# Opening a selective scan with another projection first, and spreading idle products over a wait: an eight-core kernel of four chained image blocks

## The chip, the cores and the metric

The kernel runs on the 8 cores of one Trainium2 chip. Each core computes 2 of the 16 images by the same program, and no core waits for another, so the time of a run is that of its slowest core. The metric is device time in microseconds (us). A change of under 2% is about what a measurement of this kernel cannot tell from none.

## What is computed

Four blocks follow one another on a tensor of 16 x 32 x 32 x 96: a focal modulation block, a gated convolution block, a selective scan, and windowed attention with a perceptron. The change touches the end of the second block and the start of the third. The third, cut to what matters:

```python
xs = _cross_scan(xc)                                   # 4 directions, l = 1024
x_dbl = jnp.einsum('bkdl,kcd->bkcl', xs, x_proj_weight)
dts, Bs, Cs = jnp.split(x_dbl, [R_RANK, R_RANK + N_STATE], axis=2)     # 12, 16, 16
dts = jnp.einsum('bkrl,kdr->bkdl', dts, dt_projs_weight)
dts = jax.nn.softplus(dts + dt_projs_bias[None, :, :, None])
A = -jnp.exp(A_logs).reshape(K_DIRS, d, N_STATE)
# _selective_scan, along l:
dA = jnp.exp(dt_t[..., None] * A)
dBx = (dt_t * x_t)[..., None] * B_t[:, :, None, :]
h = dA * h_prev + dBx
y = jnp.einsum('bkdn,bkn->bkd', h, C_t)
```

The end of the second block is `z = gelu(g) * concat([i, c])`, `out = z @ fc2_w.T + fc2_b`, and the shortcut.

## The kernel before

The order of the work is written out by hand: every engine has a function of its own, and semaphores join them. In the trace the prefix `d_` marks tiles of the gated convolutions and `s_` those of the scan.

**The end of the second block** (`gated_convs`). The depthwise convolution is done in 3 banks of channels. Each bank's result goes out to memory and comes back in another layout (`scratch_mix`, then `d_cv`, lines 822 and 825). VectorE multiplies it into `gg` (`gate_input`, line 952, the "gates"), which raises `z_done`: once for each of the first two banks, and twice for the third, an image at a time. TensorE then makes the tokens from the gates (`to_tokens`, seen at line 183), VectorE adds the shortcut (956), TensorE transposes (161) and ScalarE copies the result to `scan_xT` (907). Between the last convolution and the tokens TensorE runs `keep_warm`, `WAIT_WARM` = 24 products of the identity with itself (line 197), whose result nobody reads. Each fp32 product appears in the trace as two matmul records.

**The scan** (`selective_scan`). It has 96 tiles (`TILES96`): 2 images x 3 blocks of 32 channels x 16 states. A tile is 128 x 1024 fp32, with the 4 directions in the 4 quadrants of partitions. For a tile t:

- TensorE spreads row t of B over the quadrants into PSUM (`fill`), by `pick` (fp32 products with one-hot weights, on the projection `rest`, line 1231) for the first `DIRECT` tiles, and by `spread` (bf16 products on the three-part rows `s_rows`, line 1237) after that.
- ScalarE computes the decay by Exp.
- VectorE multiplies `dx` by the spread B (line 1463) and runs the scan (line 1474). For every fourth tile (`by_pool`) B comes by DMA (`load_b`) and GpSimd makes the product ("by Pool" below) instead of VectorE. The first such tile is 11.
- GpSimd multiplies the state by the row of C in `s_c_rep` (line 1548), and TensorE adds the products up over the 16 states (`summation`, line 1280).

VectorE's state buffers are a ring of 7 tiles (`RING`): a scan waits for the sum of the tile 7 before it. GpSimd multiplies a tile by C when its scan is done and its row of C is in `s_c_rep`, and makes the product of a tile by Pool 3 tiles ahead.

**The opening of the scan** (the functions `prologue`). TensorE makes three pairs of products of half a tile each: `raw` (the input of dt, read by Softplus), `inputs_of` (x in the four orders, read by `dx`) and `project` (B and C for all states, copied to `rest` by ScalarE and VectorE). Then come `fill(0)`, and four products that spread rows 0 and 1 of C, which ScalarE copies to `s_c_rep` through the two bounce banks. From `rest` two paths start: it is stored to memory, from which SyncE loads rows of C (`load_c`, line 1184, four DMAs of 128 KB a row), and it is split in three bf16 parts (`high`, `remainder`, `mid`, `low`), stored and loaded back as `s_rows` (`regroup`, line 1200), which `spread` needs.

Of the kernel before, what the change touches and what calls it, by code (L numbers as in the profile page):

```python
# [19 lines left out]
P = 128  # L20
# [744 lines left out]
def gated_convs(nc, d, k, x, gg, yT, gt, tw, tw_loaded, sc):  # L765


    with nc.cleanup_on_exit(), ExitStack() as ctx:  # L768
# [42 lines left out]
        with nc.Block() as block:  # L811
            @block.sync
            def _(sp):
# [4 lines left out]
                sp.dma_start(sc.pick[:, 0:DIRECT + C_DIRECT, :], d["pick"]).then_inc(sc.loaded, 16)  # L818
# [15 lines left out]
            def _(pe):  # L834
# [41 lines left out]
                keep_warm(nc, in_ps[0], k.ident, WAIT_WARM)  # L876
# [124 lines left out]
WAIT_WARM = 24  # L1001
# [8 lines left out]
DIRECT = 6  # L1010
C_DIRECT = 2
C_EARLY = 4
# [41 lines left out]
def bounce_plan():  # L1054
# [6 lines left out]

    for n in range(C_DIRECT):
        for h in range(2):
            put(n - AHEAD, "C", 0, n, h)
# [75 lines left out]
def selective_scan(nc, block, ph, d, k, x, sc, win, banks):  # L1140
# [31 lines left out]
    def _(sp):  # L1172
# [30 lines left out]
        for n in range(C_DIRECT, C_EARLY):  # L1203
            load_c(0, n)
# [19 lines left out]
    def _(pe):  # L1224
# [67 lines left out]
        def turn(number, kind, m, n, h):  # L1292
# [6 lines left out]
            elif kind == "C":  # L1299
                pick(out[:, :], DIRECT + n, h).then_inc(full, 1)  # L1300
# [13 lines left out]
        def prologue():  # L1314
            pe.wait_ge(sc.loaded, 16 * 4)
            for h in range(2):
                last = raw(inputs[1][:, half(h)], 0, 0, h)
# [4 lines left out]
            for h in range(2):  # L1322
                project(ysum[:, half(h)], 0, h).then_inc(split_done, 1)
            pe.wait_ge(rest_ready, 2)
            fill(0)
            pe.wait_ge(dx_ready, 1)
            for t in range(-AHEAD, 0):
                for use in filled_at(t):
                    turn(*use)
# [30 lines left out]
    def _(act):  # L1360
# [3 lines left out]
        def turn(number, kind, m, n, h):  # L1364
            src = bounce[number % BOUNCES]
            act.wait_ge(full, number + 1)
            if kind == "C":
                out(src[:, :], c_rep[:, n, half(h)], ACT.Copy).then_inc(evacuated, 1)
            elif kind == "split":
# [28 lines left out]
        def prologue():  # L1398
# [3 lines left out]
            act.wait_ge(raw_done, 1)  # L1402
            softplus(inputs[1][:, :], 0).then_inc(dt_ready, 1)
# [3 lines left out]
            high()  # L1407
            act.wait_ge(a_ready, 1)

        def step(t):  # L1410
# [9 lines left out]
            if t == 0:  # L1420
                mid(0)
# [35 lines left out]
    def _(dve):  # L1457
# [18 lines left out]
        def prologue():  # L1476
# [41 lines left out]
    def _(pool):  # L1518
# [19 lines left out]
        def step(t):  # L1538
# [695 lines left out]
def lay_out(p):  # L2234
# [33 lines left out]
    for o in range(DIRS):  # L2268
# [5 lines left out]
        for n in range(C_DIRECT):  # L2274
            pick[r0 + NS + n, DIRECT + n, r0:r0 + 32] = 1.0
# [39 lines left out]
```

## Time and profile before

| What | Value |
|---|---|
| Runs | 731.82, 749.11, 749.15 us (median 749.11) |
| Profiled execution | 735.9 us |
| Its slowest core, 7 | span 733.8 us |
| Spans of cores 0 to 6 | 728.2, 725.9, 732.5, 728.2, 720.8, 728.8, 727.0 us |
| Busy on core 7 | PE 78%, DVE 71%, POOL 49%, ACT 44% |

The profile shows one execution. The 2.1 us between 735.9 and 733.8 lie outside the span of the slowest core. PE is TensorE, PEld its weight loads, DVE VectorE, ACT ScalarE, POOL GpSimd, SP SyncE. Times in rows are us from the start of the core's span unless marked ns. In a row of the timeline an arrow in square brackets names who ended the idle time before the instruction.

### The profile page before, as it was taken

The numbers are of one execution on the slowest core, as the hardware profiler recorded it, in microseconds if no ns is written. First come the engines' busy times: TensorE is split into PE (matmuls) and PEld (weight loads), VectorE is DVE, ScalarE is ACT, GpSimd is POOL, SyncE is SP. The second block draws the span as 40 slices with busy tenths as digits, with TensorE's granted clock in tenths as the row PEclk, the third lists the DMA queues.
The fourth block names the chain that finished last, engine by engine and source line by source line (L and its number), as shares of the span: only waits on it lengthen the run. The fifth ranks groups of instructions, "written<-read, shape, count | busy, mean of one in ns | idle before, by whom it ended". The sixth has DMA issues, their size and how long they took to land.

```text
span 733.8 us, 10361 instructions; the slowest of 8 cores (720.8 to 733.8 us)
## 1 busy us (share of the span) xinstructions
PE 574.7 (78%) x4052; PEld 308.4 (42%) x4052; DVE 524.2 (71%) x765; ACT 322.1 (44%) x427; POOL 359.4 (49%) x193
## 2 busy tenths in 40 slices
PE   0866638999873687898988978698985988898795
PEld 0555525665553652232332322233341334566564
DVE  3439923632149515999999999999999998776512
ACT  0329301332138136535773853663942834444331
POOL 4015122321000005699999999699997953221001
PEclk9985557998595869999999999899996899979969
DMA  7920071000010304982232985001020100000000
GB/s 152 238 60 6 16 201 31 1 1 0 24 33 2 88 0 141 234 205 55 86 93 68 220 195 148 29 29 59 29 58 29 26 0 2 1 2 12 13 1 21
DMA packets 28561, 47.88 MB, mean 65 GB/s; under 512 B 18185, under 2 KB 19330, under 8 KB 27586
## 3 DMA queue, kind: packets, MB, share of 16 engines
q1 hardware_dynamic: 28514, 47.23, 25.2%
q8 instruction: 32, 0.52, 0.3%
q14 instruction: 15, 0.12, 0.1%
HBM read 42.20 MB, written 5.01 MB: 64 GB/s over the span
## 4 chain that ended last, share of the span: by engine, by line
DVE 29%; issue 19%; PE 11%; ACT 4%; POOL 0%; DVEq 0%; ACTq 0%
DVE s_banks L1463 12%; DVE s_state L1474 10%; PE s_banks L1825 2%; PE s_banks L1242 1%; PE s_banks L1819 1%; PE s_banks L1280 1%; DVE w_bias L1631 1%; DVE w_peak L1969 1%; DVE s_c_rep L1965 1%; PE s_banks L1753 1%; DVE s_c_rep L1971 1%; ACT s_c_rep L1926 1%; PE s_banks L1733 1%; DVE w_w_n_part L133 1%; ACT s_decay L1362 1%
## 5 line engine op out<-in xcount | busy, mean ns | idle before, releaser
L1548 POOL TENSOR_TENSOR s_state<-s_state,s_c_rep 128x1024 f32<-128x1024 f32 x95 | 222.3, 2365 | 32.8 <-DVE s_state L1474 32.7
L1280 PE MATMUL s_banks<-s_state,ident 128*128 128x512 f32 x384 | 191.2, 630 | 0.9 <-POOL s_state L1548 0.9
L1474 DVE TENSOR_TENSOR_SCAN s_state<-s_decay,s_banks 128x1024 f32<-128x1024 f32 x75 | 171.5, 2287 | 2.8 <-ACT s_decay L1362 0.3
L1280 PEld LDWEIGHTS s_banks<-s_state,ident 128*128 128x128 f32 x384 | 74.7, 200 | 106.0 <-issue 81.6
L1362 ACT ACTIVATE s_decay<-s_dt,s_a_neg 128x1024 f32<-128x1024 f32 x75 | 85.3, 1143 | 41.1 <-DVE s_state L1474 40.7
L1463 DVE TENSOR_TENSOR s_banks<-s_dx,s_banks 128x1024 f32<-128x1024 f32 x75 | 90.7, 1209 | 6.9 <-PE s_banks L1231 5.0
L1237 PE MATMUL s_banks<-s_rows,s_sel 96*128 96x512 bf16 x138 | 44.4, 405 | 41.8 <-DVE s_state L1474 41.8
L1362 ACT ACTIVATE s_banks<-s_dt,s_a_neg 128x1024 f32<-128x1024 f32 x21 | 23.5, 1119 | 86.0 <-DVE s_state L1474 86.0
L1237 PEld LDWEIGHTS s_banks<-s_rows,s_sel 96*128 96x128 bf16 x138 | 11.7, 101 | 94.7 <-DVE s_state L1474 71.2
L1536 POOL TENSOR_TENSOR s_b_rep<-s_dx,s_b_rep 128x1024 f32<-128x1024 f32 x21 | 49.6, 2362 | 0.0
L1474 DVE TENSOR_TENSOR_SCAN s_state<-s_banks,s_b_rep 128x1024 f32<-128x1024 f32 x21 | 47.6, 2266 | 0.0
L145 POOL TENSOR_TENSOR w_w_n_rstd<-w_w_n_var,minus_half 128x4 f32<-128x4 f32 x12 | 12.2, 1013 | 69.4 <-DVE w_w_n_var L140 69.3
L1521 POOL TENSOR_TENSOR s_left<-s_rest,s_part 128x1024 f32<-128x1024 f32 x2 | 4.3, 2138 | 81.4 <-ACT s_part L1362 81.4
L416 DVE COPY b_lev<-b_gel 32x512 f32<-32x512 f32 x51 | 30.4, 596 | 10.4 <-ACT b_gel L473 9.6
L1427 ACT ACTIVATE scan_y<-s_plain 32x1024 f32<-32x1024 f32 x20 | 30.6, 1530 | 0.4
L253 PE MATMUL b_ps<-b_lev,tw_chunk 96*32 96x64 f32 (+1 forms) x768 | 21.7, 309 | 9.4 <-DVE b_lev L416 5.6
L145 POOL TENSOR_TENSOR c_c_n_rstd<-c_c_n_var,minus_half 128x4 f32<-128x4 f32 x8 | 8.1, 1018 | 41.4 <-DVE c_c_n_var L140 41.4
L1242 PE MATMUL s_banks<-scan_xT,scan_wc 96*32 96x512 f32 x96 | 23.2, 858 | 2.0 <-PEq L768 2.0
L253 PEld LDWEIGHTS b_ps<-b_lev,tw_chunk 96*32 96x32 f32 (+1 forms) x768 | 20.2, 171 | 10.6 <-issue 6.0
L1242 PE MATMUL s_banks<-scan_xT,ident 96*32 96x512 f32 x96 | 23.6, 826 | 0.0
L416 ACT COPY b_lev<-b_gel 32x512 f32<-32x512 f32 x33 | 20.7, 627 | 0.5
L2000 DVE TENSOR_TENSOR xw<-xw,s_banks 128x384 f32<-128x384 f32 x8 | 4.4, 552 | 22.7 <-PE s_banks L1825 20.2
(229 smaller groups left out, 952.7 us busy)
## 6 DMA issues: line engine op xcount, KB each, us to landing
s_c_rep<-scratch_rows SPq DMA_DIRECT2D x120, 128.0 KB, 4.7
s_b_rep<-scratch_rows SPq DMA_DIRECT2D x84, 128.0 KB, 2.7
tw_chunk<-in_tw SPq DMA_DIRECT2D x5, 1152.0 KB, 19.6
tw_chunk<-in_tw SPq DMA_DIRECT2D x2, 1536.0 KB, 27.5
scratch_parts<-s_part SPq DMA_DIRECT2D x2, 768.0 KB, 4.0
scratch_rows<-s_rest SPq DMA_DIRECT2D x2, 512.0 KB, 3.1
x<-in_x SPq DMA_DIRECT2D x2, 384.0 KB, 4.3
scratch_mix<-b_acc SPq DMA_DIRECT2D x3, 256.0 KB, 2.7
```

The lines of the kernel that those rows point to most:

```text
L145: self.nc.gpsimd.tensor_tensor(self.rstd[:, u], self.var[:, u], self.minus_half[:, 0:self.tiles], ALU.pow).then_inc(self.rstdd, 1)
L253: last = nc.tensor.matmul(out[c * H:(c + 1) * H, g * B * W:(g + 1) * B * W], tile[:, ch, :], src[0:rows, ch, :, n * step:n * step + W], st ...
L416: last = copy(*spread_copy(lev[level + 1], gel[level], bank, c, s, FOCAL[level + 1][0] // 2))
L1237: return nc.tensor.matmul(out, sel[:, n % GROUP, :], rows[:, m, g, half(h)], start=True, stop=True)
L1242: last = nc.tensor.matmul(out[quadrant(o), :], weights(o), scan_half(xT[:, m], o, h), start=True, stop=True)
L1280: last = nc.tensor.matmul(ysum[:, half(h)], k.ident[:, :], state[:, t % RING, half(h)], start=(n == 0), stop=(n == NS - 1))
L1362: return nc.scalar.activation(dst, src, *a, **kw)
L1427: nc.scalar.activation(y[quadrant(o), v % DB, :].rearrange("p (r w) -> p r w", w=W), scan_view(sc.plain[quadrant(o), 0], o), ACT.Copy).the ...
L1463: nc.vector.tensor_tensor(inputs[t % 2][:, :], dx[:, u % 2, :], inputs[t % 2][:, :], ALU.mult).then_inc(multiplied, 1)
L1474: nc.vector.tensor_tensor_scan(state[:, t % RING, :], factor, term, 0.0, ALU.mult, ALU.add).then_inc(scanned, 1)
L1536: nc.gpsimd.tensor_tensor(product, dx[:, t // NS % 2, :], product, ALU.mult).then_inc(pool_multiplied, 1)
L1548: nc.gpsimd.tensor_tensor(state[:, t % RING, :], state[:, t % RING, :], c_rep[:, n, :], ALU.mult).then_inc(weighted, 1)
```

## The change

1. `WAIT_WARM` becomes (16, 16, 12). TensorE runs 16 idle products, waits for the first bank's gate, runs 16, waits for the second bank's gate, and runs 12: 44 instead of 24.
2. The scan opens with `project`, then `raw`, then `inputs_of`. ScalarE and VectorE copy `rest` before the Softplus and before `dx`. The middle part (`mid(0)`) comes ahead of the first Exp instead of behind it.
3. No row of C is made by products: all 16 come by DMA, so the first two wait for the store of `rest` as well. Ahead of `regroup(0)` SyncE loads rows 0 and 1 (before: rows 2 and 3).
4. `DIRECT` falls from 6 to 4: tiles 4 and 5 take B from `s_rows`. `by_pool` needs t >= DIRECT + 2, so tile 7 becomes a tile by Pool as well: 22 such tiles instead of 21. The picked weights shrink from 512 KB to 256 KB.

```diff
@@ gated_convs, TensorE
-                keep_warm(nc, in_ps[0], k.ident, WAIT_WARM)
+                for n, products in enumerate(WAIT_WARM):
+                    wait_earlier(pe, z_done, n)
+                    keep_warm(nc, in_ps[0], k.ident, products)
@@ constants
-WAIT_WARM = 24
+WAIT_WARM = (16, 16, 12)
-DIRECT = 6
-C_DIRECT = 2
-C_EARLY = 4
+DIRECT = 4
+C_EARLY = 2
@@ selective_scan, SyncE
         store_rows(0)
-        for n in range(C_DIRECT, C_EARLY):
+        for n in range(C_EARLY):
             load_c(0, n)
         regroup(0)
@@ selective_scan, TensorE, prologue
             for h in range(2):
+                project(ysum[:, half(h)], 0, h).then_inc(split_done, 1)
+            for h in range(2):
                 last = raw(inputs[1][:, half(h)], 0, 0, h)
             last.then_inc(raw_done, 1)
             for h in range(2):
                 last = inputs_of(bounce[h], 0, 0, h)
             last.then_inc(xs_done, 1)
-            for h in range(2):
-                project(ysum[:, half(h)], 0, h).then_inc(split_done, 1)
             pe.wait_ge(rest_ready, 2)
             fill(0)
-            pe.wait_ge(dx_ready, 1)
-            for t in range(-AHEAD, 0):
-                for use in filled_at(t):
-                    turn(*use)
+            pe.wait_ge(dt_ready, 1)
@@ selective_scan, ScalarE, prologue
-            act.wait_ge(raw_done, 1)
-            softplus(inputs[1][:, :], 0).then_inc(dt_ready, 1)
             act.wait_ge(split_done, 1)
             out(ysum[:, half(0)], rest[:, half(0)], ACT.Copy).then_inc(rest_ready, 1)
             act.wait_ge(rest_ready, 2)
             high()
+            act.wait_ge(raw_done, 1)
+            softplus(inputs[1][:, :], 0).then_inc(dt_ready, 1)
+            mid(0)
             act.wait_ge(a_ready, 1)
@@ selective_scan, GpSimd, step
-            if t < C_DIRECT:
-                pool.wait_ge(evacuated, use_number("C", 0, n, 1) + 1)
-            elif u % DB == 0:
-                pool.wait_ge(c_loaded[n], 16 * DIRS * (1 if n < C_DIRECT else u // DB + 1))
+            if u % DB == 0:
+                pool.wait_ge(c_loaded[n], 16 * DIRS * (u // DB + 1))
```

How it moves instructions, first on TensorE at the end of the second block: 4 products behind the convolution, the idle products, the tokens, the transposes.

```order
 L874 MATMUL d_banks<-scan_dp,scan_xp 96x96 x4
-L197 MATMUL d_banks<-ident 128x128 x24
+L197 MATMUL d_banks<-ident 128x128 x44
 L183 MATMUL d_banks<-gate_w,gg 128x96 x16
 L161 MATMUL d_banks<-ident,d_mixed 96x128 x16
```

Nothing moved, and 20 idle products came in. The second group of them waits for the first gate, the third for the second.

TensorE at the opening of the scan, before. `scan_wc` is in `raw`, `ident` in `inputs_of`, `scan_wbc` in `project`; `s_rest,scan_y` is a pick.

```order
L1242 MATMUL s_banks<-scan_xT,scan_wc 32x512 x8
L1242 MATMUL s_banks<-scan_xT,ident 32x512 x8
L1242 MATMUL s_banks<-scan_xT,scan_wbc 32x512 x8
L1231 MATMUL s_banks<-s_rest,scan_y 128x512 x16
L1242 MATMUL s_banks<-scan_xT,scan_wc 32x512 x4
L1280 MATMUL s_banks<-s_state,ident 128x512 x2
L1237 MATMUL s_banks<-s_rows,s_sel 128x512 x2
```

And the same place now:

```order
L1240 MATMUL s_banks<-scan_xT,scan_wbc 32x512 x8
L1240 MATMUL s_banks<-scan_xT,scan_wc 32x512 x8
L1240 MATMUL s_banks<-scan_xT,ident 32x512 x8
L1229 MATMUL s_banks<-s_rest,scan_y 128x512 x8
L1235 MATMUL s_banks<-s_rows,s_sel 128x512 x4
L1240 MATMUL s_banks<-scan_xT,scan_wc 32x512 x4
L1278 MATMUL s_banks<-s_state,ident 128x512 x2
```

The projection moved from third to first; of the 16 picks 8 are left (two a tile), and four products on `s_rows` stand where tiles 4 and 5 were picked.

SyncE at the opening, before (four DMAs a row of C or B):

```order
L1179 DMA scratch_rows<-s_rest 128x1024
L1184 DMA s_c_rep<-scratch_rows 32x1024 x8
L1197 DMA scratch_parts<-s_part 128x3x1024
L1200 DMA s_rows<-scratch_parts 96x1x1024 x2
L1184 DMA s_c_rep<-scratch_rows 32x1024 x24
L1192 DMA s_b_rep<-scratch_rows 32x1024 x4
L1184 DMA s_c_rep<-scratch_rows 32x1024 x16
```

And now:

```order
L1177 DMA scratch_rows<-s_rest 128x1024
L1182 DMA s_c_rep<-scratch_rows 32x1024 x8
L1195 DMA scratch_parts<-s_part 128x3x1024
L1198 DMA s_rows<-scratch_parts 96x1x1024 x2
L1182 DMA s_c_rep<-scratch_rows 32x1024 x8
L1190 DMA s_b_rep<-scratch_rows 32x1024 x4
L1182 DMA s_c_rep<-scratch_rows 32x1024 x16
```

The first 8 DMAs of C are now rows 0 and 1, and B of tile 7 stands ahead of row 4 of C.

## Rows read from the trace of the kernel before

**Rows 1.** Timeline of core 7, from the convolutions to the scan.

```profile
244.18 5.62 PE L197 MATMUL d_banks<-ident 128*128 128x128 f32 x48
...
246.09 2.28 DVE L952 TENSOR_TENSOR gg<-gg,d_cv 32x2048 f32<-32x2048 f32 x1 [1.95 <-DMA d_cv<-scratch_mix]
...
249.95 2.28 DVE L952 TENSOR_TENSOR gg<-gg,d_cv 32x2048 f32<-32x2048 f32 x1 [1.58 <-DMA d_cv<-scratch_mix]
...
253.23 2.35 DVE L952 TENSOR_TENSOR gg<-gg,d_cv 32x1024 f32<-32x1024 f32 x2 [0.99 <-DMA d_cv<-scratch_mix]
...
254.50 7.14 PE L183 MATMUL d_banks<-gate_w,gg 96*128 96x96 f32 x32 [4.70 <-DVE gg L952]
...
267.04 3.74 PE L1242 MATMUL s_banks<-scan_xT,scan_wc 96*32 96x512 f32 x16 [1.98 <-PEq L768]
```

**Rows 2.** Windows of core 7: busy by engine, granted clock, DMA share, GB/s.

```profile
254.00:256.00 2.00, 1.50 (x7) 1.50 (x8) 1.58 (x2) 0.00 (x0) 0.00 (x0) 0.50 0.03 8
```

**Rows 3.** Timeline of core 4, the same stretch.

```profile
237.13 8.50 PE L197 MATMUL d_banks<-ident 128*128 128x128 f32 x48
...
246.56 3.81 PE L183 MATMUL d_banks<-gate_w,gg 96*128 96x96 f32 x32 [0.94 <-DVE gg L952]
...
254.48 1.97 PE L1242 MATMUL s_banks<-scan_xT,scan_wc 96*32 96x512 f32 x12 [1.98 <-PEq L768]
```

**Rows 4.** Windows of core 4, columns as in rows 2.

```profile
240.00:243.00 3.00, 3.00 (x16) 3.00 (x15) 1.35 (x1) 0.00 (x0) 0.00 (x0) 0.50 0.52 128
...
253.00:256.00 3.00, 1.52 (x12) 0.60 (x15) 0.09 (x2) 2.08 (x3) 0.00 (x0) 1.00 0.00 0
```

**Rows 5.** Timeline of core 7, the opening of the scan and its first tiles.

```profile
270.83 1.11 ACT L1362 ACTIVATE s_dt<-s_banks,cols 128x1024 f32<-128x1024 f32 x1 [0.78 <-PE s_banks L1242]
...
274.44 1.22 DVE L1488 TENSOR_TENSOR s_dx<-s_dt,s_banks 128x1024 f32<-128x1024 f32 x1 [5.04 <-PE s_banks L1242]
...
277.81 0.69 DVE L1490 COPY s_rest<-s_banks 128x512 f32<-128x512 f32 x1 [2.15 <-PE s_banks L1242]
...
278.56 3.70 PE L1231 MATMUL s_banks<-s_rest,scan_y 128*128 128x512 f32 x8 [0.79 <-DVE s_rest L1490]
...
279.61 1.28 ACT L1362 ACT_TABLE_LOAD   x1
279.75 2.13 POOL L1521 TENSOR_TENSOR s_left<-s_rest,s_part 128x1024 f32<-128x1024 f32 x1 [81.36 <-ACT s_part L1362]
...
280.66 1.23 DVE L1463 TENSOR_TENSOR s_banks<-s_dx,s_banks 128x1024 f32<-128x1024 f32 x1 [2.15 <-PE s_banks L1231]
...
281.47 1.48 SPq L1184 DMA_DIRECT2D s_c_rep<-scratch_rows  x3
...
282.16 2.29 DVE L1474 TENSOR_TENSOR_SCAN s_state<-s_decay,s_banks 128x1024 f32<-128x1024 f32 x1 [0.27 <-ACT s_decay L1362]
...
283.54 5.42 PE L1231 MATMUL s_banks<-s_rest,scan_y 128*128 128x512 f32 x12 [1.28 <-ACT s_c_rep L1362]
...
287.28 1.23 DVE L1463 TENSOR_TENSOR s_banks<-s_dx,s_banks 128x1024 f32<-128x1024 f32 x1 [2.83 <-PE s_banks L1231]
...
290.35 1.66 SPq L1200 DMA_DIRECT2D s_rows<-scratch_parts  x2
290.75 1.21 DVE L1463 TENSOR_TENSOR s_banks<-s_dx,s_banks 128x1024 f32<-128x1024 f32 x1
```

**Rows 6.** Timeline of core 7: tile 11, by Pool, and tile 12.

```profile
321.75 2.27 DVE L1474 TENSOR_TENSOR_SCAN s_state<-s_banks,s_b_rep 128x1024 f32<-128x1024 f32 x1
...
323.94 1.21 DVE L1463 TENSOR_TENSOR s_banks<-s_dx,s_banks 128x1024 f32<-128x1024 f32 x1
```

**Rows 7.** DMAs of line 1184 issued in 281.4 to 283.4, then in 291.9 to 293.8.

```profile
DMA to landing us min/median/max: 2.9/3.2/3.4
...
DMA to landing us min/median/max: 4.0/4.2/5.4
```

**Rows 8.** The page's groups: C's multiplication on GpSimd, with busy, mean, idle before.

```profile
L1548 POOL TENSOR_TENSOR s_state<-s_state,s_c_rep 128x1024 f32<-128x1024 f32 x95 | 222.3, 2365 | 32.8 <-DVE s_state L1474 32.7
```

More of the change, by code:

```diff
@@ L817, in _ @@
                     sp.dma_start(dst[:, :], d[name]).then_inc(sc.loaded, 16)
-                sp.dma_start(sc.pick[:, 0:DIRECT + C_DIRECT, :], d["pick"]).then_inc(sc.loaded, 16)
+                sp.dma_start(sc.pick[:, 0:DIRECT, :], d["pick"]).then_inc(sc.loaded, 16)
                 sp.dma_start(sc.sel_f32, d["sel"].rearrange("p n m -> p (n m)")).then_inc(sc.loaded, 16)
@@ L1060, in put @@
         plan.append((tile, tile + AHEAD if read is None else read, kind, m, n, h))
-    for n in range(C_DIRECT):
-        for h in range(2):
-            put(n - AHEAD, "C", 0, n, h)
     for v in range(1, UNITS):
@@ L1298, in turn @@
                     merge(out, h, range(DB)).then_inc(full, 1)
-            elif kind == "C":
-                pick(out[:, :], DIRECT + n, h).then_inc(full, 1)
             elif kind == "split":
@@ L1321, in prologue @@
             last.then_inc(xs_done, 1)
-            for h in range(2):
-                project(ysum[:, half(h)], 0, h).then_inc(split_done, 1)
             pe.wait_ge(rest_ready, 2)
             fill(0)
-            pe.wait_ge(dx_ready, 1)
-            for t in range(-AHEAD, 0):
-                for use in filled_at(t):
-                    turn(*use)
+            pe.wait_ge(dt_ready, 1)
         def step(t):
@@ L1366, in turn @@
             act.wait_ge(full, number + 1)
-            if kind == "C":
-                out(src[:, :], c_rep[:, n, half(h)], ACT.Copy).then_inc(evacuated, 1)
-            elif kind == "split":
+            if kind == "split":
                 act.wait_ge(rest_stored, 16 * m)
@@ L1419, in step @@
             out(dt[:, u % 2, :], inputs[t % 2][:, :] if by_pool(t) else decay[:, t % DECAYS, :], ACT.Exp, scale=a_neg[:, index:index + 1]).then_inc(exp_ready, 1)
-            if t == 0:
-                mid(0)
             if u and n == DRAIN_AT:
@@ L1485, in prologue @@
             nc.vector.tensor_reduce(sc.fold[:, :], k.ident[:, :].rearrange("p (o i) -> p i o", o=DIRS), AX.X, ALU.add).then_inc(skip_ready, 1)
+            dve.wait_ge(split_done, 2)
+            nc.vector.tensor_copy(rest[:, half(1)], ysum[:, half(1)]).then_inc(rest_ready, 1)
             dve.wait_ge(dt_ready, 1)
@@ L1488, in prologue @@
             nc.vector.tensor_tensor(dx[:, 0, :], dt[:, 0, :], banks[:, 6 * HALF:8 * HALF], ALU.mult).then_inc(dx_ready, 1)
-            dve.wait_ge(split_done, 2)
-            nc.vector.tensor_copy(rest[:, half(1)], ysum[:, half(1)]).then_inc(rest_ready, 1)
         def tiles(first, end):
@@ L2264, in lay_out @@
     put("kb", qkvb[C:2 * C])
-    wbc, sel, pick = np.zeros((C, P), f), np.zeros((3, DIRS, GROUP, GROUP, P), f), np.zeros((P, DIRECT + C_DIRECT, P), f)
+    wbc, sel, pick = np.zeros((C, P), f), np.zeros((3, DIRS, GROUP, GROUP, P), f), np.zeros((P, DIRECT, P), f)
     xp, dp = np.zeros((RANK, DIRS, C), f), np.zeros((RANK, DIRS, C), f)
@@ L2273, in lay_out @@
             pick[r0 + n, n, r0:r0 + 32] = 1.0
-        for n in range(C_DIRECT):
-            pick[r0 + NS + n, DIRECT + n, r0:r0 + 32] = 1.0
         for n in range(GROUP):
```

## Prediction

> **What bounds the kernel now.** I read the spans of the eight cores first: core 7 is the slowest, so the sum is made on it. The kernel is a chain of stages, and the change touches two places. In each I asked which wait ends last.
>
> Between the convolutions and the scan, the timeline of core 7 [rows 1] shows the gates coming out of VectorE one by one, each behind a DMA. TensorE runs its 48 records of idle products early, sits idle for 4.70 us, and only then makes the tokens. The window at the tokens' start shows a granted clock of 0.50, that is 1.2 GHz [rows 2]. From there to the scan TensorE, VectorE and ScalarE hand work to each other, so all of it is on the path. The reader can see what the clock costs on core 4, where the tokens start 0.94 us behind the last idle product [rows 3] and the clock is at its upper level (1.00, 2.4 GHz, still so at 253 to 256) [rows 4]: 32 records take 3.81 us there and 7.14 us on core 7.
>
> In the scan VectorE sets the pace: a tile it multiplies itself costs it 290.75 - 287.28 = 3.47 us [rows 5], a tile by Pool 323.94 - 321.75 = 2.19 us [rows 6]. GpSimd has 32.8 us of idle time in front of its multiplications by C, nearly all of it spent waiting for VectorE [rows 8]. So a shift of VectorE's first tiles is a shift of the whole scan. At the opening VectorE waits twice for TensorE: 2.15 us before the multiplication of tile 0, and 2.83 us before that of tile 1, because the four products for C, one of which waits 1.28 us for a ScalarE copy out of the bounce banks, stand ahead of tile 1's B [rows 5].
>
> **The idle products.** One record takes 5.62 / 48 = 0.117 us at the full clock [rows 1]. Of the 88 records, the first 32 run from 244.18 to 247.9. The first gate is done at 246.09 + 2.28 = 248.37; 32 more end at 252.1. The second gate is done at 249.95 + 2.28 = 252.23; the last 24 end at 255.1 with a little for the release. The tokens started at 254.50, so they are now 0.6 us late, since they stand behind the products in TensorE's queue. VectorE, ScalarE and the transposes wait behind the tokens. What it buys is the clock: TensorE's longest gap becomes some 0.5 us instead of 4.70. From the tokens' start to the scan's first product it took 267.04 - 254.50 = 12.54 us on core 7 [rows 1] and 254.48 - 246.56 = 7.92 us on core 4 [rows 3]. The difference, 4.62 us, less 0.6 gives **4.0 us**. The bounds are -0.6 (the clock falls anyway) and 4.62 (no delay). I take 4.0, because core 4 is the same program in the state that the change makes. Core 4 itself has no such gain to get and is late by some us; with 13 us in hand it does not set the time.
>
> The Trainium skill, in "TensorE: Matmul & The Clock Gate", section "A second HAM failure mode: psum-queue depth-cycling", says that frequent short idle spells between groups of matmuls can make the clock drop and recover over and over. By that rule the split groups would not hold the clock, and the tokens would only be late. Core 4's window, busy for 1.52 of 3.00 us at 1.00 [rows 4], speaks against it here.
>
> **The new opening.** In the times of the trace before (without the shift above): three pairs of products end at about 270.83, 274.44 and 277.8 [rows 5], some 3.6 us each, whichever comes first.
>
> - The projection is out at 270.8, and VectorE's copy of `rest` ends 0.69 us later, at 271.5, where it ended at 278.5: **7.0 us earlier** for the store, the C rows and the bf16 parts.
> - The raw pair is out at 274.4; Softplus (1.11) ends at 275.6, the middle part at 276.7 if it takes as long, and the table load with the Exp (279.61 to 282.16, 2.5 us) at 279.2.
> - The inputs are out at 277.8. `dx` (1.22) ends at 279.0. `fill(0)` no longer waits for `rest`; it starts at 277.7 and takes 280.66 - 278.56 = 2.10 us to release VectorE: 279.8.
> - VectorE multiplies tile 0 at 279.8 (1.23), scans at 281.0 (2.29), and is free at 283.3. `fill(1)` is right behind `fill(0)`, out at about 281.5. So tile 1 is multiplied at 283.3 instead of 287.28: **4.0 us**.
>
> The removed C products and their copies are what held 2.83 us of that; the rest is the 1.2 us of tile 0. The bounds: 1.2 us if tile 1's B comes late all the same, and 4.7 us (2.83 and the larger part of the 2.15) if the fills overlap the pair ahead. Nothing here is likely to be lost, since no engine's work in the opening grows. The smaller load of picked weights is issued in the block before, ahead of the convolutions, and costs nothing either way.
>
> **Tile 7 by Pool.** VectorE saves 3.47 - 2.19 = **1.3 us**. GpSimd gets 2.4 us more, covered by its waits for VectorE; uncovered it would give back 1.1 us.
>
> **C rows by DMA, and B from the rows from tile 4 on.** These are costed at nothing, and the cover is this. SyncE's first C DMA came 281.47 - 278.5 = 3.0 us behind `rest`: now 274.5. At 0.49 us each (1.48 for 3), row 0 is issued by 276.5 and landed 3.4 us later [rows 7], at 279.9; GpSimd wants it at the end of the first scan, 283.3. The parts: GpSimd started on them 1.25 us behind `rest`, so now at 272.7, and the loads of `s_rows` were issued 290.35 - 279.75 = 10.6 us later; the middle part is now 0.7 us late behind Softplus, which gives 284.0. They are issued by 285.7 and, at the 5.4 us of the slowest DMA behind them, landed at 291.1. Tile 4 is multiplied at 283.3 + 3 x 3.47 = 293.7. Row 2 of C stands behind those loads: issued by 287.7, landed at 291.9, while the scan of tile 2 ends at 290.2. GpSimd is thus 1.7 us late; then come tiles 2 and 3 and tile 7's product (three times 2.4), done at 299.1. VectorE wants that product at 304.1, so 5.0 us are left, and the ring of 7 states hides the rest. If that cover is gone, each us past it is a us of the scan.
>
> **Sum.** 735.9 - 4.0 - 4.0 - 1.3 = **726.6 us** on the scale of the profiled execution (its span of 733.8 and the 2.1 around it). The median of the runs shown, 749.11, is 13.2 above that execution, and one run is 4.1 below it. Against a median like that one the same gain ends at 739.8; the range takes it in. A difference under 2% is hardly told from none here.
>
> **The rivals.**
>
> - *The clock falls anyway* (the rule above, or idle products that do not hold it). The tokens are 0.6 late and as slow as before: 735.9 + 0.6 - 5.3 = 731.2. Against it: on core 7 the idle records average 0.117 us, the pace of the full clock. Chance 0.10.
> - *The clock is low as the products begin*, as on core 4, where 48 records took 8.50 us [rows 3]. On core 7, 40 more add 4.7 us: the tokens start at 257.4 at the full clock, and the scan at 265.3, a gain of 1.7 instead of 4.0: 728.9. Chance 0.10.
> - *Slower than before: the products stay at the low clock throughout.* A record then takes 3.00 / 16 = 0.188 us [rows 4], 88 take 16.5 us, and the tokens start at 260.7, 6.2 late, and slow: 735.9 + 6.2 - 5.3 = 736.8. The point from which it decides: idle products that end more than 5.3 us behind 254.50. For it: they wait for nothing once they are late. Against it: on core 4 the clock rose before they were over, since 48 records at 0.188 are 9.0 us and took 8.50 [rows 3]. Chance 0.05.
> - *The DMAs come late.* With 12 more DMAs (two rows of C, one of B) in the first tiles, a landing of 12 us in place of 4.2 makes tile 7's product 2.8 us late: 729.4. Against it: 3.2 and 4.2 us in the medians of two stretches [rows 7]. Chance 0.05.
> - *Another core's luck.* Core 7 was 5.6 above the median core; with the cores closer together the same gain ends near 721. Chance 0.08, about all of "faster by over 2%" (under 721.2).
>
> The forecast, 724 to 730, gets the other 0.62.
>
> **How the numbers follow.** The predicted time is the forecast's, 726.6. The range runs from 719 (the last rival, some us lower) to 741 (the slower rival and a median like the one shown, less the gain). Faster by over 2%: 0.08. Slower by over 2% (over 750.6): 0.02. Within 2%: 0.90.
>
> **What the profile after would show.** Idle products in three groups with gaps under 1 us, the tokens' 32 records in about 3.8 us at a granted clock of 1.00, and some 8 us from the tokens to the scan, on the cores that took 12.5. On VectorE no wait of 2.8 us in front of tile 1, tile 1's multiplication some 16.3 us behind the scan's first product (before: 20.2), and the first scan from `s_b_rep` at tile 7. GpSimd's multiplication of tile 2 waits for a DMA of C, and VectorE waits for none. The forecast is wrong if the tokens' records still take 0.4 us each, if VectorE waits on TensorE for `s_rows` at tile 4 or on GpSimd at tile 7, or if the later part of the scan gives back what its opening won.

## The result, and the profile after

The changed kernel takes **726.43 us** (median of 6 runs, 724.35 to 729.43), the kernel before beside it 742.57 (6 runs, 731.82 to 768.09). Some runs of the kernel before were slow ones, and here and below the ratios compare fast runs alone: **0.9889**, 95% interval 0.9859 to 0.9919, some 8 us or 1.1% less. That is less than 2%, and by its interval clear of the noise. The profiled execution took 726.84 us, forecast 726.6. The view of the cores shows spans and mean granted clocks (cores 3 to 6 lie between 721.7 and 722.7 us):

```profile
core: us from the first to the last instruction, mean granted TensorE clock
core 0: 724.9 us, clock 0.859
core 1: 717.7 us, clock 0.883
core 2: 723.9 us, clock 0.877
...
core 7: 718.8 us, clock 0.881
```

Core 0 is the slowest now, not core 7, so I cut each core's span at two marks: the first idle product, and the scan's first product. Each number is the difference of two starts in the timelines.

| us | idle products start | to scan's first product | to tile 8's multiplication | scan's first product to end |
|---|---|---|---|---|
| before, core 7 | 244.18 | 22.86 | 44.4 | 466.8 |
| before, core 4 | 237.13 | 17.35 | 44.4 | 466.3 |
| before, core 0 | 238.56 | 23.19 | 44.4 | 466.5 |
| after, core 0 | 238.46 | 19.16 | 39.30 | 467.3 |
| after, core 2 | 244.04 | 18.85 | 39.66 | 461.0 |
| after, core 6 | 241.08 | 20.65 | 39.08 | 460.3 |

Core 2 after stands where core 7 stood before, with its products at 244.0: it wins 4.0 us up to the scan and 5.8 behind it, and ends at 723.9 instead of 733.8. Core 0 won 4.0 and 5.1 (to tile 8) as well and lost 6 to 7 us in the last stage: up to the row of line 1953 at 606.53 it had taken 348.9 us from the scan's first product, core 6 348.5, and from there to the end 118.4 against 111.8.

The mean of the eight spans fell by 6.4 us, from 728.2 to 721.8. Of that, the stretch from the first idle product to the scan gave 2.1 us (mean 21.9 before, 19.7 after) and the stretch behind it 5.6 (467.1, then 461.5); the first idle product itself came 1.3 us later (239.2, then 240.5). Before, cores 1 and 4 took only 19.96 and 17.35 us in the first of these stretches, so the mean had less to win there than core 7.

**Between the convolutions and the scan**, timeline of core 0 (against rows 1):

```profile
238.46 3.84 PE L197 MATMUL d_banks<-ident 128*128 128x128 f32 x32
...
242.63 3.84 PE L197 MATMUL d_banks<-ident 128*128 128x128 f32 x32 [0.33 <-DVE gg L954]
...
247.00 2.94 PE L197 MATMUL d_banks<-ident 128*128 128x128 f32 x24 [0.53 <-DVE gg L954]
...
248.44 2.35 DVE L954 TENSOR_TENSOR gg<-gg,d_cv 32x1024 f32<-32x1024 f32 x2 [1.49 <-DMA d_cv<-scratch_mix]
...
249.78 3.74 PE L183 MATMUL d_banks<-gate_w,gg 96*128 96x96 f32 x32
...
257.62 3.73 PE L1240 MATMUL s_banks<-scan_xT,scan_wbc 96*32 96x512 f32 x16 [1.98 <-PEq L768]
```

Windows of core 0 (busy by engine, granted clock, DMA share, GB/s), the first over the tokens:

```profile
250.00:254.00 4.00, 4.00 (x38) 4.00 (x38) 2.19 (x3) 0.00 (x0) 0.00 (x0) 1.00 0.00 0
...
680.00:700.00 20.00, 17.91 (x110) 12.88 (x110) 5.66 (x18) 7.89 (x20) 1.00 (x1) 0.50 0.00 1
```

The gaps of 0.33 and 0.53 us stand where one of 4.70 was. The clock is at 1.00 (2.4 GHz) under the tokens, which take 3.74 us for 7.14; from their start to the scan it is 7.84 us for 12.54. Before, the tokens came 1.27 us behind the start of the last gate row (254.50 - 253.23, [rows 1]); here they come 1.34 behind it (249.78 - 248.44), so they are hardly late.

That holds for one half of the cores: 0, 1, 2 and 7. Core 6, timeline and two windows:

```profile
241.08 13.00 PE L197 MATMUL d_banks<-ident 128*128 128x128 f32 x88
...
249.01 2.35 DVE L954 TENSOR_TENSOR gg<-gg,d_cv 32x1024 f32<-32x1024 f32 x2 [1.52 <-DMA d_cv<-scratch_mix]
...
253.92 3.71 PE L183 MATMUL d_banks<-gate_w,gg 96*128 96x96 f32 x32
...
261.73 1.98 PE L1240 MATMUL s_banks<-scan_xT,scan_wbc 96*32 96x512 f32 x10 [1.98 <-PEq L768]
```

```profile
241.00:244.00 3.00, 3.00 (x14) 2.92 (x14) 2.20 (x1) 0.49 (x1) 0.00 (x0) 0.50 0.44 102
...
247.00:250.00 3.00, 3.00 (x27) 3.00 (x27) 1.48 (x2) 0.00 (x0) 0.00 (x0) 0.96 0.22 68
```

Here the products begin at 0.50 (1.2 GHz), some 0.21 us a record (3.00 / 14), and the 88 take 13.00 us instead of some 10.6 of work. They run through, no gate delays them, and the tokens start 4.91 us behind the last gate row where 1.27 is possible. Cores 3 to 6 were all like this (5.32, 4.37, 3.22 and 4.91 us). The clock is up by then, so they too take 7.8 us from the tokens to the scan.

**The opening**, timeline of core 0 (against rows 5). Behind the scan's first product, 257.62:

```profile
261.39 0.69 DVE L1477 COPY s_rest<-s_banks 128x512 f32<-128x512 f32 x1 [1.41 <-PE s_banks L1240]
...
264.96 1.11 ACT L1355 ACTIVATE s_dt<-s_banks,cols 128x1024 f32<-128x1024 f32 x1 [1.79 <-PE s_banks L1240]
...
268.48 1.22 DVE L1480 TENSOR_TENSOR s_dx<-s_dt,s_banks 128x1024 f32<-128x1024 f32 x1 [6.40 <-PE s_banks L1240]
...
270.38 1.23 DVE L1453 TENSOR_TENSOR s_banks<-s_dx,s_banks 128x1024 f32<-128x1024 f32 x1 [0.68 <-PE s_banks L1229]
...
273.85 1.21 DVE L1453 TENSOR_TENSOR s_banks<-s_dx,s_banks 128x1024 f32<-128x1024 f32 x1
...
276.39 3.76 SPq L1182 DMA_DIRECT2D s_c_rep<-scratch_rows  x8
...
283.42 4.68 POOL L1536 TENSOR_TENSOR s_state<-s_state,s_c_rep 128x1024 f32<-128x1024 f32 x2 [3.53 <-DMA s_c_rep<-scratch_rows]
...
294.74 2.27 DVE L1464 TENSOR_TENSOR_SCAN s_state<-s_banks,s_b_rep 128x1024 f32<-128x1024 f32 x1
...
296.92 1.21 DVE L1453 TENSOR_TENSOR s_banks<-s_dx,s_banks 128x1024 f32<-128x1024 f32 x1
```

`rest` is out 4.5 us behind that mark (before: 11.5), tile 0 is multiplied at 12.8, tile 1 at 16.23 with no wait (before: 20.24), the first scan of a product by Pool is tile 7's (294.74), and tile 8 follows at 39.30. The page's group of GpSimd's multiplications (against rows 8) reads:

```profile
L1536 POOL TENSOR_TENSOR s_state<-s_state,s_c_rep 128x1024 f32<-128x1024 f32 x95 | 222.1, 2360 | 31.6 <-DVE s_state L1464 28.0
```

The idle time is still 31.6 us, but only 28.0 of it is for VectorE now: 3.53 of the other 3.6 are the wait for row 2 of C, at 283.42.

### The profile page after: what moved, and what is told of

It is laid out like the page before. It is cut to its first block, busy times and chain, and to the rows that moved or that the text cites. A ratio compares the mean times of both kernels' runs of the same rounds, so it can differ in the third digit from the quotient of the medians.

```text
span 724.9 us, 10422 instructions; the slowest of 8 cores (717.7 to 724.9 us)
## 1 busy us (share of the span) xinstructions
PE 575.1 (79%) x4078; PEld 311.0 (43%) x4078; DVE 523.1 (72%) x764; ACT 319.5 (44%) x423; POOL 361.6 (50%) x194
## 4 chain that ended last, share of the span: by engine, by line
DVE 27%; issue 20%; PE 14%; ACT 3%; POOL 0%; DVEq 0%; ACTq 0%
DVE s_banks L1453 11%; DVE s_state L1464 9%; PE s_banks L1278 2%; PE s_banks L1813 2%; PE s_banks L1240 2%; PE s_banks L1807 2%; DVE w_bias L1619 1%; DVE w_peak L1957 1%; DVE s_c_rep L1953 1%; PE s_banks L1229 1%; ACT s_c_rep L1914 1%; PE s_banks L1741 1%; PE s_banks L197 1%; DVE s_c_rep L1959 1%; PE s_banks L1721 1%
## 5 line engine op out<-in xcount | busy, mean ns | idle before, releaser
L1536 POOL TENSOR_TENSOR s_state<-s_state,s_c_rep 128x1024 f32<-128x1024 f32 x95 | 222.1, 2360 | 31.6 <-DVE s_state L1464 28.0
L1464 DVE TENSOR_TENSOR_SCAN s_state<-s_decay,s_banks 128x1024 f32<-128x1024 f32 x74 | 169.2, 2287 | 2.6
L1526 POOL TENSOR_TENSOR s_b_rep<-s_dx,s_b_rep 128x1024 f32<-128x1024 f32 x22 | 51.8, 2354 | 0.0
L1464 DVE TENSOR_TENSOR_SCAN s_state<-s_banks,s_b_rep 128x1024 f32<-128x1024 f32 x22 | 49.8, 2265 | 0.0
```

What stands on the lines that cost most here:

```text
L1464: nc.vector.tensor_tensor_scan(state[:, t % RING, :], factor, term, 0.0, ALU.mult, ALU.add).then_inc(scanned, 1)
L1526: nc.gpsimd.tensor_tensor(product, dx[:, t // NS % 2, :], product, ALU.mult).then_inc(pool_multiplied, 1)
L1536: nc.gpsimd.tensor_tensor(state[:, t % RING, :], state[:, t % RING, :], c_rep[:, n, :], ALU.mult).then_inc(weighted, 1)
```

## The experiments

All of them compute the whole reference; what is added or taken away is idle products, order, or where a row comes from. Each stands against runs of the kernel before on the same chip. Those of 1 and 2 ran on one chip; those of 4 and 5 and the first of 7 on a second; those of 3 and 6 and the second of 7 on a third.

**1. The products alone, and the opening alone.** The kernel before with the first hunk of the change:

```diff
-                keep_warm(nc, in_ps[0], k.ident, WAIT_WARM)
+                for n, products in enumerate(WAIT_WARM):
+                    wait_earlier(pe, z_done, n)
+                    keep_warm(nc, in_ps[0], k.ident, products)
...
-WAIT_WARM = 24
+WAIT_WARM = (16, 16, 12)
```

> The kernel before with only the idle products changed: (16, 16, 12) behind the gates, scan opening as before. My theory (two separate gains): on cores whose idle products start at the full clock, the stretch from the third gate to the scan's first product falls from 13.8 or 13.0 us to about 9.3; on cores that start them at the low clock it does not fall, and the tokens are 3 to 4 us late. The slowest core is mostly one of the former: 731 to 733 us where before has 735, ratio 0.995. Rival (the opening is what counts): ratio 0.999 or more. The scan's first product to the multiplication of tile 1 stays at 20.2 us by both.

And the changed kernel with the old number of products, `WAIT_WARM = (24,)`, untied:

> The changed kernel with 24 idle products in one group, as before. My theory: the first product of the scan to tile 1's multiplication takes 16.2 us, to tile 8's 39.1 to 39.7 (before: 44.4), and third gate to first product stays at 13.0 to 13.8 on the cores that start the products at the full clock. Time 5.3 us under before, ratio 0.993. Rival (the two parts help each other, since the clock at the opening matters): tile 1 at more than 17 us because the pairs of products run at the low clock, ratio 0.996 or more.

Measured: 733.22 us against 736.23, ratio 0.9971 (0.9949 to 0.9993), and 730.98, ratio 0.9937 (0.9915 to 0.9959). Their product is 0.9908, and the whole change measured 0.9889, repeated 0.9863: the parts add, within their intervals. The ratio 0.995 that I expected of the products lies just inside the first interval. They made 2.1 us by the ratio (0.5 to 3.8), not 4.0; the trace has the 4 us on the cores that had something to win. From the last gate row to the scan seven of its cores need 9.2 to 9.4 us and core 4, low at its start, 12.1; before, four needed 13.8, two 13.0, one 12.1 and one 9.2. Part of the missing half is this mix: from the first idle product to the scan the mean of the eight cores fell from 21.9 us to 19.1, by 2.8 and not by 4.0. What took the rest from the slowest core I did not find. The opening alone has tile 1 at 16.2 to 16.3 us and tile 8 at 39.1 to 39.7, as in the whole change.

**2. Is it the ties or the number?** One block of 44 products without ties, `WAIT_WARM = (44,)`:

> The changed kernel with the 44 idle products in one group and no waits for the gates. Theory A (the number of products is what holds the clock): 88 records of 0.117 us fill the same 10.3 us, the clock stays at 1.00 until the tokens, and the time is that of the changed kernel, ratio to before 0.989. Theory B (the ties matter, since they keep the products from ending too early when the gates are late): on cores with late gates a gap of over 1 us before the tokens and some at the low clock, 1 to 3 us more. On cores that start at the low clock both give the same lateness of 3 to 4 us.

And the old 24 products, tied, `WAIT_WARM = (12, 8, 4)`:

> The changed kernel with 12, 8 and 4 idle products in the three groups: 24 in all, as before, but tied to the gates. Theory (ties hold the clock with fewer products): gaps of TensorE are about 1.5, 2 and 1.2 us on a core at the full clock, the tokens run at 1.00 and are not late at all; on cores that start at the low clock the 48 records are done before the third gate, so the 3 to 4 us of lateness go. Ratio to before 0.984 to 0.989. Rival (the number counts): TensorE is busy for only 5.6 of 10.3 us, the clock falls before the tokens on most cores, the stretch from the third gate to the scan is 12 to 13.8 us, ratio 0.993.

Measured: 729.17, ratio 0.9904 (0.9877 to 0.9932); and 731.86, ratio 0.9950 (0.9923 to 0.9976). Timeline of core 4 with the one block:

```profile
238.54 10.09 PE L197 MATMUL d_banks<-ident 128*128 128x128 f32 x88
...
249.31 3.81 PE L183 MATMUL d_banks<-gate_w,gg 96*128 96x96 f32 x32 [0.69 <-DVE gg L954]
...
257.23 1.08 PE L1240 MATMUL s_banks<-scan_xT,scan_wbc 96*32 96x512 f32 x6 [1.98 <-PEq L768]
```

Timeline of core 3 with 24 tied ones, then its window over the tokens:

```profile
235.40 2.94 PE L197 MATMUL d_banks<-ident 128*128 128x128 f32 x24
...
239.51 2.05 PE L197 MATMUL d_banks<-ident 128*128 128x128 f32 x16 [1.16 <-DVE gg L954]
...
243.41 1.40 PE L197 MATMUL d_banks<-ident 128*128 128x128 f32 x8 [1.85 <-DVE gg L954]
...
246.07 7.14 PE L183 MATMUL d_banks<-gate_w,gg 96*128 96x96 f32 x32 [1.26 <-DVE gg L954]
...
258.60 1.08 PE L1240 MATMUL s_banks<-scan_xT,scan_wbc 96*32 96x512 f32 x4 [1.98 <-PEq L768]
```

```profile
246.00:248.00 2.00, 1.93 (x9) 1.93 (x10) 1.15 (x2) 0.00 (x0) 0.00 (x0) 0.50 0.04 8
```

The 88 records in a block do as well as in three groups: the tokens take 3.81 us, and 7.92 us pass to the scan. The 48 tied ones lose the clock on seven of eight cores, on this one with gaps of 1.16, 1.85 and 1.26 us, all well under the old 4.70: 7.14 us for the tokens and 12.53 to the scan, as with one early block. So the change holds the clock by more records, and with 88 of them the ties are not needed for it. With the one block the clock held even on cores 2 and 5, where the tokens waited 1.39 us for the gate: they too took 3.81 us.

The Trainium skill, "TensorE: Matmul & The Clock Gate", section "A second HAM failure mode: psum-queue depth-cycling", says that frequent short idle spells between groups of matmuls can make the clock drop and recover. The trace of the 48 tied ones agrees: with gaps of 1.16 to 1.85 us the window reads 0.50. In the changed kernel, with gaps of 0.33 and 0.53 us, it reads 1.00. The next experiment shows that the length of one gap does not decide either.

**3. A number in between**, `WAIT_WARM = (16, 12, 8)`:

> The changed kernel with 16, 12 and 8 idle products (72 records instead of 88). At the full clock the groups end 0.4, 1.0 and 0.2 us ahead of what they wait for, so the clock should hold and the tokens come out with no delay, 0.1 to 0.3 us earlier; on cores that start at the low clock 16 records fewer make the tokens 1.9 us less late (2.5 us instead of 4.4). Ratio to before 0.987 to 0.989. Rival (the clock falls in gaps this long, as with 12, 8 and 4): third gate to scan at 12 to 13.8 us on most cores, ratio 0.993 or more.

Measured: 728.71, ratio 0.9893 (0.9865 to 0.9920), beside the changed kernel's 727.85 and 0.9863 in the same set. Timeline of core 2, then a window that holds its third group and parts of the gaps beside it:

```profile
245.37 2.94 PE L197 MATMUL d_banks<-ident 128*128 128x128 f32 x24 [0.40 <-DVE gg L954]
...
249.67 2.05 PE L197 MATMUL d_banks<-ident 128*128 128x128 f32 x16 [1.35 <-DVE gg L954]
...
252.29 3.81 PE L183 MATMUL d_banks<-gate_w,gg 96*128 96x96 f32 x32 [0.57 <-DVE gg L954]
```

```profile
249.00:252.00 3.00, 2.05 (x16) 1.86 (x16) 1.60 (x2) 0.00 (x0) 0.00 (x0) 1.00 0.17 52
```

On the three cores with a high clock at the start, 72 records do the same as 88 (9.18 us from the last gate row to the scan), with gaps of 1.13 to 1.35 us between the second group and the third. So a gap of over 1 us does not by itself make the clock fall; with fewer products around such gaps, in the kernel of 48, it fell. On the five cores that started low the tokens are 2.2 to 3.45 us behind the gate instead of 3.2 to 5.3. The intervals of the two kernels overlap; I call it even.

**4. Can the low start be cured upstream?** 20 idle products ahead of the convolutions, and 4 behind each of their banks but the last:

```diff
+                keep_warm(nc, in_ps[0], k.ident, 20)
                 for bank in range(BANKS):
                     convolve(bank)
+                    if bank < BANKS - 1:
+                        keep_warm(nc, in_ps[0], k.ident, 4)
```

> The changed kernel with 20 idle products ahead of the first convolution bank and 4 behind each of the first two. Meant for the cores that start the idle products at the low clock and are 3 to 4 us late with the tokens. Theory (the clock at the end of the convolutions decides, and it follows what TensorE did before): the products start at 0.117 us a record on all eight cores, no core has tokens more than 0.6 us behind the third gate, and the last convolution bank takes 2.0 us and not 3.6. Ratio to before 0.984 to 0.988. Rival (too little work, or the clock falls in spite of it): a mix of cores as in the changed kernel, ratio 0.989 or more.

Measured: 728.17, ratio 0.9916 (0.9885 to 0.9947): nothing better. Core 7, timeline and window:

```profile
231.85 3.10 PE L253 MATMUL d_banks<-d_lev,tw_chunk 128*32 128x64 f32 x128 [1.99 <-issue]
...
236.40 11.58 PE L197 MATMUL d_banks<-ident 128*128 128x128 f32 x88
```

```profile
234.00:237.00 3.00, 3.00 (x47) 2.66 (x40) 0.91 (x2) 0.49 (x1) 0.00 (x0) 0.50 0.73 173
```

TensorE is still idle for 1.99 us ahead of the last bank, and in the window behind, though it is fully busy, the clock is at 0.50 as the idle products before the tokens begin (236.40). The tokens come 2.9 to 3.75 us behind the last gate row on five cores. Over the 13 other profiled executions (the kernels here, before and after) 34 of 104 cores began these products low, 1 to 5 of 8 in each. What decides which cores is open.

**5. The order alone, and C by DMA alone.** The kernel before with `project` first, `rest` copied first, and Softplus and `mid(0)` behind `high()`:

```diff
             for h in range(2):
+                project(ysum[:, half(h)], 0, h).then_inc(split_done, 1)
+            for h in range(2):
                 last = raw(inputs[1][:, half(h)], 0, 0, h)
...
-            for h in range(2):
-                project(ysum[:, half(h)], 0, h).then_inc(split_done, 1)
```

> The kernel before (24 idle products, rows 0 and 1 of C by products, six picked tiles) with only the order of the opening changed: projection, raw, inputs; rest copied first, the middle part ahead of the first Exp. My working gives tile 0 multiplied 1.2 us earlier or a little more (first product of the scan to it 12.4 us, before 13.6), and tile 1 about 2 us earlier (18.2 instead of 20.2), since four C products still stand ahead of its B but no longer wait for ScalarE. Rival (the order alone carries the whole 4.0 us): 16.2 for tile 1.

And the kernel before with no picked row of C:

```diff
-C_DIRECT = 2
-C_EARLY = 4
+C_DIRECT = 0
+C_EARLY = 2
```

> The kernel before, in its old order and with six picked tiles, but all rows of C by DMA (rows 0 and 1 loaded ahead of the parts). My working: tile 0 unchanged (13.6 us behind the first product), tile 1 at 17.4 instead of 20.2, since its B stands right behind tile 0's. Rival (GpSimd waits so long for rows 0 and 1 that VectorE waits too): the later tiles are not 2.8 us earlier, at tile 8 less than 2 us.

Measured: 732.19, ratio 0.9982 (0.9948 to 1.0015); and 739.5, ratio **1.0067** (1.0035 to 1.0100), slower than before. Timeline of core 2 with the order alone:

```profile
265.17 3.73 PE L1242 MATMUL s_banks<-scan_xT,scan_wbc 96*32 96x512 f32 x16 [1.98 <-PEq L768]
...
277.92 1.23 DVE L1462 TENSOR_TENSOR s_banks<-s_dx,s_banks 128x1024 f32<-128x1024 f32 x1 [0.68 <-PE s_banks L1231]
...
283.09 1.23 DVE L1462 TENSOR_TENSOR s_banks<-s_dx,s_banks 128x1024 f32<-128x1024 f32 x1 [1.62 <-PE s_banks L1231]
```

Timeline of core 3 with C by DMA alone:

```profile
295.65 13.98 POOL L1548 TENSOR_TENSOR s_state<-s_state,s_c_rep 128x1024 f32<-128x1024 f32 x6 [7.39 <-DMA s_c_rep<-scratch_rows]
...
331.13 1.23 DVE L1463 TENSOR_TENSOR s_banks<-s_dx,s_banks 128x1024 f32<-128x1024 f32 x1 [0.96 <-POOL s_dx L1529]
...
384.00 1.23 DVE L1463 TENSOR_TENSOR s_banks<-s_dx,s_banks 128x1024 f32<-128x1024 f32 x1 [2.33 <-POOL s_dx L1529]
```

With the order alone tile 1 still waits 1.62 us for TensorE (the C products) and is multiplied 17.9 us behind the first product, a gain of 2.3; by the ratio that gain is not told from none. With C by DMA alone tile 1 comes at 17.3 and tile 8 at 41.45, a gain of 2.9 us, and all of it is given back: from the scan's first product to the end core 3 takes 466.5 us, five of the eight cores 466.5 to 467.0, as before. The rows show the way back: GpSimd waits 7.39 us for its row of C, works off the backlog, and so makes `dx` of the next block late. VectorE waits 0.96 us for it at tile 16 and 2.33 at tile 32, 3.3 in all; the other cores wait 1.9 to 3.7. In the whole change the projection comes 7 us earlier, GpSimd waits 3.5, and its profiled execution has neither wait.

This explains a gain of nothing, not a loss of 0.7%, some 4.9 us. Of that I can place only what the slowest core shows: core 0 takes 476.0 us from the scan's first product to the end, 358.1 of them up to the last stage and 117.8 in it, where core 3 takes 354.4 and 112.1. The rest of the loss stays open. **In these runs C by DMA cost nothing visible behind the new order, and did alone**; the two were not compared with nothing else changed, since the new opening also picks two tiles fewer and makes tile 7 by Pool.

**6. The cover made thinner**: in the changed kernel rows 0 and 1 of C load behind `s_rows`, `C_EARLY = 0`. The changed kernel again stands beside it.

> The changed kernel with all rows of C loaded behind the parts (none ahead of them), so that row 0 lands at about 25 us behind the scan's first product instead of some 13. GpSimd then starts its first multiplication some 8 us later than in the changed kernel. Theory A (my prediction's cover: only tile 7's product and the ring of states bind): VectorE loses under 0.5 us up to tile 8 and nothing after. Theory B (what the kernel with C by DMA alone suggests: the product dx of the next block, which GpSimd makes behind tile 12, comes late): nothing is lost up to tile 8, and VectorE waits 2 to 4 us for that product at tile 16 or at tile 32. Ratio to before 0.989 by A, 0.992 to 0.995 by B.

> The changed kernel itself, beside its variants on one chip: ratio to before 0.989 (0.986 to 0.992), as in the result. It tells nothing between theories; it is the base for the other three.

Measured: 730.18, ratio 0.9887 (0.9833 to 0.9940, few runs), and 727.85, ratio 0.9863 (0.9831 to 0.9896). The interval of the first holds what both theories expect, so the times do not tell; the traces do. Core 2 at the opening, and core 5 at tile 32, both with C late:

```profile
278.14 9.30 POOL L1536 TENSOR_TENSOR s_state<-s_state,s_c_rep 128x1024 f32<-128x1024 f32 x4 [10.47 <-DMA s_c_rep<-scratch_rows]
```

```profile
376.38 2.34 POOL L1519 TENSOR_TENSOR s_dx<-s_dt,s_xs 128x1024 f32<-128x1024 f32 x1
...
378.75 1.23 DVE L1453 TENSOR_TENSOR s_banks<-s_dx,s_banks 128x1024 f32<-128x1024 f32 x1 [2.06 <-POOL s_dx L1519]
```

A wait of 10.5 us on GpSimd costs VectorE nothing up to tile 8 (39.0 to 39.8 us, as in the changed kernel), and 0.5 to 2.1 us on seven of eight cores at the `dx` of a later block. That is theory B, with a wait at the lower end of the 2 to 4 us that I had put on it or under it. From the scan's first product to the last stage its cores take 350.3 to 351.6 us, the changed kernel's in its profiled execution 348.4 to 349.3. The cover is thin in the changed kernel as well: VectorE's waits on core 0 of its repeat, where GpSimd had waited 5.6 us for C, include this one (us in total, times, longest).

```profile
DVE s_banks L1453 <- POOL s_dx L1519: 1.4, 1, 1.4
```

**7. Tile 7 by VectorE.** `by_pool` from `DIRECT + 4` on, everything else as changed; run twice.

```diff
-    return t % 4 == 4 - 1 and DIRECT + 2 <= t < TILES96 - 1
+    return t % 4 == 4 - 1 and DIRECT + 4 <= t < TILES96 - 1
```

> The changed kernel with tile 7's product by B back on VectorE (21 tiles by Pool, the first of them 11). If VectorE sets the pace, the scan's first product to the multiplication of tile 12 is 1.25 us longer than in the changed kernel and the rest is the same: about 1.3 us slower than it, ratio to before 0.991. Rival (GpSimd is so full in the first image that its extra product is given back): no difference in that stretch by the end of the first image.

> The changed kernel with tile 7 on VectorE once more, beside the changed kernel on one chip. If the tile's place is worth its 1.25 us on VectorE, the ratio to before is 0.002 above that of the changed kernel; the stretch from the scan's first product to tile 8 is 40.4 to 40.9 instead of 39.1 to 39.7. Rival (it is worth more, since one more picked or spread tile loads TensorE too): 0.004 or more.

Measured: first 736.47, ratio 0.9986 (0.9947 to 1.0025), from six runs that scatter from 728.7 (the profiled one) to 737.3, then 730.43, ratio 0.9926 (0.9901 to 0.9951), against 0.9863 of the changed kernel beside it. Tile 8 is multiplied at 40.3 to 40.9 us, 1.2 later than on the cores with 39.1: the trace confirms the 1.3 us up to there. The ratios of the second set differ by 0.0063, some 4.6 us with about 2 us of uncertainty on each side, which is on the side of the rival of 0.004 or more: the measured time says more than 1.3. From the scan's first product to the last stage the cores take 351.1 us in the mean of the second run (351.4 in the first), against 348.7 in the changed kernel and 349.2 in its repeat, so about 2 us are seen in the scan. VectorE has later waits for TensorE (0.5 to 2.1 us, past 560 us), but they differ as much between cores of one kernel, and I could not tie them to tile 7. **The rest of that difference stays open.**

## Why the prediction was right, and which of its steps were not

- **The total.** 726.6 against 726.84 in the profiled execution and a median of 726.43. The forecast gain of 9.3 us is a ratio of 0.9874, inside the measured interval, and the opening with tile 7 gave most of it. That it came so close is in part luck: the sum was made on core 7, and core 0 set the time, after losing 6 to 7 us in the last stage, where nothing was predicted. Its window from 680 to 700 reads 0.50, with 110 records in 20 us; core 4, in the same window:

```profile
680.00:700.00 20.00, 16.09 (x132) 11.49 (x132) 8.65 (x30) 7.47 (x18) 2.01 (x2) 0.66 0.01 1
```

  Without that, core 2 would have ended the execution 1.0 us earlier. The last stage took 117.8 to 118.6 us on 9 of the 112 cores of the 14 profiled executions, core 0 here among them, and 111.6 to 114.1 on the others. None of the nine is in the three kernels that make rows 0 and 1 of C by products (24 cores); that can be chance, and the cause is open.
- **The clock, 4.0 us: right in mechanism, and in size** on cores whose products start at the high clock: 4.7 us less from tokens to scan (12.54 to 7.84), of which 0.0 to 0.3 is lost to lateness (1.27 to 1.61 us behind the last gate row against 1.27), not 0.6. That the clock falls all the same is refuted, by the window at 1.00; it was the case for 24 tied products (experiment 2). For the kernel as a whole the term was too large: 2.1 us by experiment 1, whose interval ends at 3.8, and 2.1 in the mean of the eight cores. Core 7 was a core with the full 4.0 to win, and the cores that start low were left out of the sum.
- **The low start: a rival I gave 0.10, found on four of eight cores.** There the tokens are 2 to 4 us late, on three of the four more than the 2.9 of that rival. From the start of the products to the scan such a core needs 19.3 to 20.65 us, where it needed 17.35 on core 4 before: one like core 4 loses up to 3.3 us. It does not show in the time, since core 4 had 13 us in hand before, and cores 3, 5 and 6 were not low then (22.3 to 23.7 us) and so won 1.7 to 4.0 all the same.
- **The slower rival** needed 0.188 us a record throughout. On core 6 the products began at 241.08 and the window at 247 already reads 0.96, so 13.0 us is the cost, not 16.5.
- **The opening, 4.0 us: right up to tile 1.** Behind the first product I had `rest` out at 4.5, and the starts of Softplus at 7.4, of `dx` at 10.8, and of the multiplications of tile 0 at 12.8 and tile 1 at 16.3; measured 4.5, 7.3, 10.9, 12.8 and 16.23.
- **C rows by DMA at nothing: the value held, the cover that I named was the wrong one.** This is the step whose reason failed. I had taken tile 7's product and the ring of states as what GpSimd's lateness would run into first. Experiments 5 and 6 show `dx` of the next block, at tile 16 or 32. GpSimd was 2.4 us late at tile 2 (283.42, against the end of the scan at 281.05), not 1.7. I had used the median landing of 4.2 us for a row of four DMAs, and the slowest of them decides. DMAs of C issued in 276.3 to 278.3 on core 0:

```profile
DMA to landing us min/median/max: 3.6/3.9/5.5
```

- **Tile 7 by Pool, 1.3 us**: confirmed at tile 8; up to the last stage it is about 2 us, and the measured time has an unexplained remainder beyond that.
- **A cost I had not seen.** "No engine's work in the opening grows" held, and still the clock fell there on cores 0 to 2. It can fall in the old opening as well: core 3 before reads 0.50 from 285 to 288, and core 0 with the products alone 0.58 from 278 to 281, where VectorE waits 0.33 us for the picks of tile 3. So that it falls because TensorE has less to do there is not shown. Core 1 after:

```profile
276.63 3.75 PE L1229 MATMUL s_banks<-s_rest,scan_y 128*128 128x512 f32 x4 [0.72 <-DVE s_state L1464]
...
280.42 1.23 DVE L1453 TENSOR_TENSOR s_banks<-s_dx,s_banks 128x1024 f32<-128x1024 f32 x1 [0.49 <-PE s_banks L1229]
```

```profile
276.00:279.00 3.00, 2.37 (x3) 1.17 (x4) 2.96 (x3) 1.15 (x1) 2.35 (x1) 0.50 0.78 207
```

  Four picks take 3.75 us at 0.50, where eight took 3.70 [rows 5]. VectorE waits 0.49 us, and tile 8 is 0.2 to 0.6 us later on cores 0 to 2 than on the others.

## What to carry to other kernels

Idle products that bridge a wait are bought by their number: here 88 records held the clock with or without ties, 72 tied ones did too, and 48 did not, tied or in one early block, on the cores that began them at the high clock. Each record more is paid on the cores that start low, where 88 took 11.4 to 13.0 us and 72 took 11.2. A gain on one core is not the gain of the kernel: look at all eight, and at those in another state. When an engine off the path is made to wait, follow its queue past the nearest consumer to the next thing that it makes for the pacing engine; the late `dx` was waited for at tiles 16 and 32, the late rows of C belong to the first three. And move the producer with the longest tail to the front before giving it more to carry: with the DMA rows alone the kernel was 0.7% slower, behind the earlier projection no loss showed.

## What the runs showed of the hardware

- The granted clock was 0.50 in windows in which TensorE was busy for all of 3.00 us (core 6 at 241; core 7 at 234 in experiment 4), and 1.00 on core 4 before in one where it was busy for 1.52 [rows 4].
- In the opening the clock falls on some cores and not on others: four picks took 3.75 us at 0.50 on core 1 after, where eight had taken 3.70 on core 7 before [rows 5].
- A gap of 1.35 us between two groups of idle products left the window at 1.00 (experiment 3, core 2); three gaps of 1.16 to 1.85 us around 48 records ended at 0.50 (experiment 2, core 3).
- 88 idle records took 10.1 us in one block at the high clock (0.115 us each), and 11.4 to 13.0 us where they begin at the low one.
- The last stage took about 118 us instead of 112 on 9 of 112 cores; its mean granted clock on core 0 after is 0.80, on core 6 0.88.
